# Convolution stage of a decoder layer: one GpSimd add replaced by accumulating transposes, and norm, product and load steps reordered

### Which function is being tuned?

```python
x = x + attn(layernorm(x), Wqkv, bqkv, Wo, bo)
x = x + xattn(ctx, ctx, layernorm(x), ssm_kernel, D, head_dim=8)
x = x + ffn(layernorm(x), gate_w, w1, b1, w2, b2)

def xattn(k, v, q, ssm_kernel, D, head_dim):      # 32 heads of 8 rows, L = 512
    kv = einsum('bhil,bhjl->bijhl', k_, v_)
    y = irfft(rfft(kv, n=2 * L) * rfft(ssm_kernel, n=2 * L))[..., :L]
    out = einsum('bijhl,bhil->bjhl', y + kv * D, q_)
    return out
```

### Which lines change?

- GpSimd's fifth addition (`acc` into slot 5) is gone. TensorE transposes slot 5 and `acc` in turn into the same place of PSUM, the second accumulating onto the first: eight passes instead of four. VectorE's fold into `acc` now waits until TensorE has turned the previous head's.
- VectorE's products of block 0 of head n+1 stand directly behind the fold, ahead of the output addition, its statistics and the low part of head n-2.
- The mean and variance of head n+2's rows are taken at the end of the step. ScalarE's `spreads` and VectorE's `guess` move from the end of a step to the next one: `spreads` behind `kv_hi`, `guess` behind the products of block 1.
- The load of the middle rows is issued one step earlier in the pipeline (head n+3, behind the context load of the same step) instead of at the start of the step that uses them.

```diff
 # sync engine, body(step)
-                if front:
-                    h = sp.snap(front.n)
-                    ge(sp, S["mid_normed"], front.n - 1)
-                    sp.dma_start(mid_rows[front.parity][:], mid_v[bass.ds(h * P, P), :]).then_inc(mid_loaded[front.parity], 16)
                 if tail:
...
                     sp.dma_start(ctx_rows[:], src).then_inc(S["ctx_loaded"], 16)
+                    ge(sp, S["mid_normed"], early.n - 1)
+                    sp.dma_start(mid_rows[early.parity][:], mid_v[bass.ds(h * P, P), :]).then_inc(mid_loaded[early.parity], 16)
 # GpSimd, body(step)
                         if j >= 2:
-                            pool.wait_ge(S["half_summed"], tail.n * 5 + j)
+                            pool.wait_ge(S["half_summed"], tail.n * 4 + j)
                         pool.tensor_tensor(t[:, :, a * P:(a + 1) * P], t[:, :, a * P:(a + 1) * P],
                                            t[:, :, b * P:(b + 1) * P], ALU.add).then_inc(S["half_summed"], 1)
-                    pool.wait_ge(S["half_summed"], tail.n * 5 + 4)
-                    pool.tensor_tensor(t[:, :, 5 * P:6 * P], t[:, :, 5 * P:6 * P], acc[:, :, 0:P],
-                                       ALU.add).then_inc(S["half_summed"], 1)
 # ScalarE, body(step)
                     act.activation(kv_hi[split.parity][:], pairs[split.parity][:], ACT.Copy).then_inc(S["kv_hi_done"], 1)
+                if split or out:
+                    spreads(split, out)
                 if front:
...
                     act.activation(q[:, :, P:KX], src[:, :, 0:64], ACT.Copy).then_inc(S["qT_out"], 1)
-                if front or tail:
-                    spreads(step, front, tail)
 # VectorE, body(step)
-                front, split, conv, tail, out = (step.head(d) for d in (2, 1, 0, -1, -2))
+                front, split, conv, tail, out, last = (step.head(d) for d in (2, 1, 0, -1, -2, -3))
                 if conv:
                     products(conv, 1)
+                if split or out:
+                    guess(step, conv, last)
                 if front:
                     dve.wait_ge(mid_loaded[front.parity], front.k * 16 + 16)
                     norm_stats(front, 0, mid_rows[front.parity][:])
...
                     products(conv, 3)
-                if front:
-                    norm_mean_var(front, 0)
                 if conv:
                     dve.wait_ge(S["terms_done"], conv.n * 4 + 4)
-                    ge(dve, S["half_summed"], conv.n * 5)
+                    ge(dve, S["acc_turned"], conv.n)
                     t = terms[conv.parity][:]
                     dve.tensor_tensor(acc[:], t[:, :, 0:2 * P], t[:, :, 2 * P:4 * P], ALU.add).then_inc(S["acc_folded"], 1)
                     dve.wait_ge(S["acc_folded"], conv.n + 1)
                     dve.tensor_tensor(acc[:, :, 0:P], acc[:, :, 0:P], acc[:, :, P:2 * P], ALU.add).then_inc(S["acc_done"], 1)
+                if split:
+                    products(split, 0)
                 if tail:
...
+                if front:
+                    norm_mean_var(front, 0)
                 if tail:
                     norm_mean_var(tail, 1)
-                if split:
-                    products(split, 0)
-                if front or tail:
-                    guess(step, split, out)
 # TensorE, body(step)
                 if tail:
-                    pe.wait_ge(S["half_summed"], tail.n * 5 + 5)
+                    pe.wait_ge(S["half_summed"], tail.n * 4 + 4)
+                    pe.wait_ge(S["acc_done"], tail.n + 1)
                     ge(pe, S["out_done"], tail.n)
+
                     for k in range(KT):
-                        ins = pe.transpose(out_bank[:, k * P:(k + 1) * P], terms[tail.parity][:, k, 5 * P:6 * P], ident[:])
+                        t = terms[tail.parity][:, k]
+                        for n, rows in enumerate((t[:, 5 * P:6 * P], acc[:, k, 0:P])):
+                            ins = pe.matmul(out_bank[:, k * P:(k + 1) * P], rows, ident[:], start=(n == 0), stop=(n == 1), is_transpose=True)
                     ins.then_inc(S["acc_turned"], 1)
```

More of the change, by code:

```diff
@@ L884, in newton, with spreads @@
                 ins.then_inc(S["shift_done"], 1)
-            def spreads(step, front, tail):
-                if front:
-                    act.wait_ge(stats_chain[0], front.n * 2 + 2)
-                if tail:
-                    act.wait_ge(stats_chain[1], tail.n * 2 + 2)
+            def spreads(split, out):
+                if split:
+                    act.wait_ge(stats_chain[0], split.n * 2 + 2)
+                if out:
+                    act.wait_ge(stats_chain[1], out.n * 2 + 2)
                 act.activation(half_var[:], mean_var[:, :, 1], ACT.Identity, bias=minus_half_eps[:], scale=-0.5)
@@ L970, in norm_mean_var, with guess @@
                 dve.bn_aggr(mean_var[:, w, :], stats[:, w, :]).then_inc(stats_chain[w], 1)
-            def guess(step, split, out):
-                if split:
[L975 to L978, removed]
+            def guess(step, conv, last):
+                if conv:
+                    dve.wait_ge(S["mid_normed"], conv.n + 1)
+                if last:
+                    dve.wait_ge(S["out_normed"], last.n + 1)
+                dve.wait_ge(S["spread_done"], step.n + 2)
                 dve.reciprocal(rstd[:], spread[:]).then_inc(S["guess_done"], 1)
```

### What does the profiler show before the change?

One profiled execution on the slowest core, in us unless ns is written; L12 is line 12 of the kernel. 1 busy time (PEld: TensorE's weight loads), 2 busy tenths in 40 slices (PEclk: granted clock), 3 DMA queues, 4 the chain that ended last, 5 costly groups with the idle time before them and its releaser, 6 DMA issues.

```text
span 2748.6 us, 42534 instructions
## 1 busy us (share of the span) xinstructions
PE 2520.4 (92%) x14600; PEld 2126.4 (77%) x14600; DVE 1193.1 (43%) x2201; ACT 1147.1 (42%) x2835; POOL 751.9 (27%) x707
## 2 busy tenths in 40 slices
PE   6989999999995788888699999999999999999998
PEld 5777777777774777777588888888888888888887
DVE  4656666666644888888431221212221222112221
ACT  3666566666655566665332222222222222222222
POOL 2333333433322888888000000000380000000000
PEclk8999999999988999999799999999999999999999
DMA  6456565565642344444440111011240111101100
GB/s 139 80 92 101 88 100 92 94 108 88 106 72 81 125 155 154 155 155 139 157 144 33 62 62 62 8 54 62 92 138 1 62 62 62 49 14 62 62 16 16
DMA packets 129939, 233.64 MB, mean 85 GB/s; under 512 B 12312, under 2 KB 20792, under 8 KB 129824
## 3 DMA queue, kind: packets, MB, share of 16 engines
q1 hardware_dynamic: 125104, 223.12, 33.2%
q0 software_dynamic: 2560, 8.39, 1.0%
q10 hardware_dynamic: 2160, 0.53, 0.1%
HBM read 131.18 MB, written 50.50 MB: 66 GB/s over the span
## 4 chain that ended last, share of the span: by engine, by line
PE 51%; DMA 0%; DVE 0%; ACT 0%; issue 0%; SPq 0%; DVEq 0%; ACTq 0%
PE moe_bank L742 17%; PE moe_bank L744 17%; PE moe_bank L743 17%; DMA w_stage<-in_w 0%; DVE w_lo L1374 0%; ACT L1318 0%; SPq L1241 0%; SPq L1245 0%; DVE x_rows L1405 0%; ACT w_hi L1304 0%; DVE h_lo L1388 0%; ACT hid L1318 0%; SPq L1233 0%; ACT h_hi L1322 0%; DVE tile_sum L1337 0%
## 5 line engine op out<-in xcount | busy, mean ns | idle before, releaser
L1388 DVE TENSOR_TENSOR h_lo<-hid,h_hi 128x512 fp32r<-128x512 f32 x256 | 182.7, 714 | 1077.9 <-ACT h_hi L1322 1077.9
L1318 ACT ACTIVATE hid<-moe_bank,b_cols 128x512 f32<-128x512 f32 x256 | 176.6, 690 | 1023.2 <-PE moe_bank L744 1023.2
L742 PE MATMUL moe_bank<-z_hi,w_hi 128*128 128x512 f32 x1024 | 399.4, 390 | 3.0 <-DVE w_lo L1374 3.0
L742 PE MATMUL moe_bank<-w_hi,h_hi 128*128 128x512 f32 x1024 | 398.5, 389 | 1.2 <-DVE h_lo L1388 1.2
L743 PE MATMUL moe_bank<-z_lo,w_hi 128*128 128x512 f32 x1024 | 399.3, 390 | 0.0
L744 PE MATMUL moe_bank<-z_hi,w_lo 128*128 128x512 f32 x1024 | 399.1, 390 | 0.0
L744 PE MATMUL moe_bank<-w_hi,h_lo 128*128 128x512 f32 x1024 | 398.4, 389 | 0.0
L743 PE MATMUL moe_bank<-w_lo,h_hi 128*128 128x512 f32 x1024 | 398.3, 389 | 0.0
L742 PE MATMUL conv_y<-kv_hi,taps_hi 128*128 128x320 f32 (+1 forms) x640 | 203.2, 318 | 79.1 <-DVE terms L997 56.8
L461 DVE TENSOR_REDUCE row_max<-attn_bank 128x2 f32<-128x512 f32 (+1 forms) x192 | 132.8, 691 | 271.8 <-PE attn_bank L564 146.2
L742 PEld LDWEIGHTS moe_bank<-z_hi,w_hi 128*128 128x128 f32 x1024 | 192.6, 188 | 43.1 <-issue 3.0
(11 more groups left out here) (180 smaller groups left out, 4884.0 us busy)
## 6 DMA issues: line engine op xcount, KB each, us to landing
q_stack<-r_hi SPq DMA_DIRECT2D x64, 256.0 KB, 7.0
k_stack<-r_hi SPq DMA_DIRECT2D x64, 256.0 KB, 5.8
z_hi<-zT_d SPq DMA_DIRECT2D x16, 1024.0 KB, 7.6
z_lo<-zT_d SPq DMA_DIRECT2D x16, 1024.0 KB, 9.7
x_rows<-x_d SPq DMA_DIRECT2D x16, 1024.0 KB, 8.5
x_in<-in_x SPq DMA_DIRECT2D x16, 512.0 KB, 4.5
q_stack<-r_lo SPq DMA_DIRECT2D x32, 256.0 KB, 8.1
k_stack<-r_lo SPq DMA_DIRECT2D x32, 256.0 KB, 8.0
```

The lines of the kernel that those rows point to most:

```text
L742: pe.matmul(out, lhs[0], rhs[0], start=first, stop=False)
L1318: act.activation(hid[:, j % 2, :], h_bank[j % 4][:], ACT.Gelu_apprx_tanh, bias=b1_cols[:, e, j:j + 1]).then_inc(h_bank_free, 1)
L1388: dve.tensor_tensor(h_lo[:, j % 2, :], hid[:, j % 2, :], h_hi[:, j % 2, :].bitcast(F32), ALU.subtract).then_inc(h_low, 1)
```

### What were the times without the change?

| what | value |
|---|---|
| time, median of 3 runs | 2751.14 us (2747.89 to 2758.91) |
| time of the profiled execution | 2750.25 us |
| its span in the profile | 2748.6 us |
| mean granted TensorE clock | 0.97 |
| busy share of the span | TensorE 92%, VectorE 43%, ScalarE 42%, GpSimd 27% |
| from 1060 to 1110 us, in the convolution stage: busy of 50 us | TensorE 41.30, VectorE 44.47, ScalarE 29.77, GpSimd 41.74 |

### What was predicted before the run?

VectorE was taken to set the 13.52 us step; without its 1.46 us load wait, 12.06 us plus 0.2 us of small waits gives about 12.3 us, 38 us less over 31 steps: 2713 us, between 2704 and 2731.

### Did it help?

New time over old: 0.9832, so faster.

The changed kernel takes 2706.34 us (median of 4 runs, 2702.95 to 2710.13) against 2752.01 us of the kernel before: 0.9832 of it, with a 95% interval of [0.9805, 0.9859]. A second measurement gave 2707.79 against 2748.63 us, 0.9863 [0.9848, 0.9877]. So it is faster by 41 to 46 us, 1.4 to 1.7%.

The account below looks back on a forecast made before the run.

Parts of the forecast that it names:

- The load of the middle rows: VectorE's only regular wait, 1.46 us a step; loading the rows a step earlier removes it.
- GpSimd's slack: GpSimd waits 2.1 us a step for VectorE's fold, so has slack; work drops to 10.4 us, its loop 11.9 us a step.
- The earlier block 0: With the missing fifth addition, VectorE's earlier block 0 products keep the followers below VectorE; alone they would bring little.
- The strongest rival: Spreads moved after VectorE's last work hold back context copies and pairs: 2 us a step, about 2768 us; slower 0.03.
- TensorE's four more passes: They add 0.46 us a step to TensorE's 11.0 us, making 11.5 us, still below VectorE.
- 0.2 us of new small waits: Allowance a step on VectorE's 12.06 us, for the spreads and the fold's wait on the transposes.

### Why was the prediction right, and where it was not?

The main cause: the kernel before was held at 13.5 us a step by at least two loops of about that length, one through GpSimd's additions and low part and VectorE's fold (13.6 us), one through VectorE's products of block 0 and TensorE (13.5 us). The change shortened both at once, and moved the load and the norm steps so that no new wait took their place: 12.20 us a step, 1.32 us less, 40.8 us over 31 steps. Its parts don't add up: each of the four (fifth addition, block 0, norm steps, load), put back alone into the changed kernel, cost 1.13 us a step or more of the 1.32 (13.33 to 13.98 us a step).

**The load of the middle rows.** The prediction took VectorE as what sets the pace, with 12.06 us of its own work and 1.46 us of waiting for the load, and the time of the changed kernel followed from taking the wait away. The sum came out (12.3 us a step forecast, 12.20 measured; 2713 us forecast, 2706 measured), and VectorE's own work is as it was read: in mid-stage, 12.45 us from fold to fold less 0.39 us of waits is 12.06 us. But taking the wait away is not what made the kernel faster: with the early load alone in the kernel before, the step stayed at 13.53 us and the time at 0.9992 [0.9980, 1.0004]. VectorE's wait merely moved to TensorE and ScalarE. The wait for the load was slack that another loop left.

**GpSimd's slack.** This step failed. The fold is VectorE's two additions of slots 0 to 3 of `terms` into `acc`; the low part is GpSimd's subtraction that makes `kv_lo`. The prediction read from GpSimd's 2.1 us of idle time before the fold's release that it had slack, and summed its loop over two steps, through the low part, TensorE's block 0 and VectorE's round, as 11.9 us a step. The loop that binds is shorter and goes at one point through no semaphore: VectorE's fold reads two SBUF operands and stands still while GpSimd reads SBUF. In the kernel before, 21 of 22 folds in mid-stage end 1.07 to 1.10 us behind GpSimd's low part. One round is 0.08 us to GpSimd's start, 5.27 us for four additions, 1.28 us for the fifth, 5.15 us for the low part, small gaps, and 1.8 us to the end of the fold's second addition: 13.62 us in the trace (from 1107.98 to 1121.60 us). Without the fifth addition it is 12.3 us, and in the changed kernel no fold from 950 to 1250 us ends less than 12.28 us behind the one before it. So the pace that the prediction put at 12.3 us, as VectorE's work of 12.06 us and an allowance, has GpSimd's round as its floor, which the prediction had at 10.4 us of work and 11.9 us in a loop; that the two come out alike is luck. With the fifth addition put back into the changed kernel the step was 13.33 us, all 23 folds in mid-stage ended 1.07 to 1.09 us behind the low part, and they took up to 2.9 us instead of 1.22. With only the early load added to the kernel before, all 22 folds ended 1.08 to 1.09 us behind it, 13.63 us apart. With a spare addition on GpSimd that no other engine waited for it was 12.75 us; with a spare fill as long, which reads nothing, 12.23 us. So the removed addition was no mere helper that keeps a follower below VectorE, as the prediction had it: it lay on the path.

The Trainium skill says the same (SBUF — State Buffer, section "SBUF: two separate sides"): VectorE and GpSimd share a pair of SBUF ports under an exclusive lock, held for a whole instruction, and a VectorE instruction with two SBUF inputs contends there only with a GpSimd instruction that reads SBUF. The traces agree with that page on all three points: the held fold ends 1.08 us behind GpSimd, an addition of GpSimd stretched from 1.04 to 2.02 us behind the fold, and the fill didn't hold the fold's first addition, 1.22 to 1.23 us beside it.

**The earlier block 0.** The prediction gave it no price and put TensorE's 2.5 us of waits a step down as slack. For the wait for products, 1.9 of the 2.5 us, that is wrong: it was part of a loop, products of block 0 at the end of VectorE's step, then TensorE's blocks 2 and 3, the products of block 3, the fold and the rest of VectorE's step, 13.6 us in the trace of the kernel before. With only block 0's products put back into the changed kernel the step was 13.39 us; TensorE waited 2.2 us a step for VectorE, and VectorE 1.9 us for TensorE, while no fold was held.

**The strongest rival, that the moved spreads hold up the context copies.** The spreads are ScalarE's three small operations on mean and variance; had they held VectorE up by 2 us a step, the time would have been about 2768 us. It didn't come about: from 950 to 1250 us VectorE has no wait for ScalarE in the list of the changed kernel. The runs show the reverse. With the mean and variance, the spreads and the guess in their old places, and block 0 moved, VectorE waited 0.6 us a step for the spreads and 1.1 us for copies that stood behind them, and the step was 13.55 us. The move of the spreads belongs to the move of block 0, whose products used to cover them; so does the early load: with the load late again in the changed kernel, VectorE's wait for it was 2.6 us, not 1.46, and the kernel took 2762 us, more than before.

**TensorE's four more passes.** Forecast at 0.46 us a step, measured 0.11 us from one pass to the next, 0.44 us for four, on an engine that had room.

**The size.** The prediction allowed 0.2 us of new small waits on top of 12.06 us. VectorE's new wait for TensorE alone is 9.3 / 24 = 0.39 us a step in mid-stage; the average of 12.20 us is lower because it has the end of the stage in it, where the last output addition but one came 10.18 us behind the one before it, and 13.43 us in the kernel before. The difference of the medians was 45.7 us, and 40.8 us when measured again; the steps account for 40.8 us of it; of the 47.3 us between the two profiled executions, 4.4 us fall ahead of the stage that the change touches and are none of its doing.

What stays open: how far the loop through block 0 lies behind the one through GpSimd in the kernel before. The one through GpSimd shows in nearly every fold there; the other is close, as VectorE waits for TensorE in 9 of 22 steps, by up to 0.3 us, but it was shown to hold the step only in the changed kernel with that part put back. The kernel before without the fifth addition, or with block 0 alone moved, was not run. In the changed kernel, 10 of 24 folds still end 1.07 to 1.10 us behind the low part (15 of 24 in a second trace of it), so VectorE's own work and GpSimd's round are about equally long there.

### What carries over to other kernels?

When an engine waits in a tuned pipeline, its wait is not yet a gain: look for other loops of the same length, through each engine in turn, and expect little from a part that shortens only one of them. Judge such a change as a whole: here the early load added alone brought nothing, and each part taken out alone cost nearly the whole gain or more, so neither trial gives a part's share.

An instruction whose duration varies from step to step can hide a wait that no table of waits lists. Compare its end with the ends on the engine beside it: a constant distance points to what it waited for, and a spare instruction there can test it. Where VectorE adds two SBUF tiles, an SBUF-reading GpSimd instruction that is under way is a wait for it.

### What did the runs show of the hardware?

- A VectorE addition of two SBUF tiles, 128 x 1024, takes 1.22 us alone. Started under a GpSimd instruction that reads SBUF, it ends 1.07 to 1.10 us behind that one, however long it has stood (up to 1.7 us), and the profile counts the standing as busy.
- The hold works both ways and by whole instructions: GpSimd's spare addition, 1.04 us when not held, took 2.02 us behind such a fold, and the fold's second addition 1.41 instead of 0.69 us behind that.
- A GpSimd fill, writing only, didn't hold the fold's first addition (1.22 to 1.23 us beside it).
- VectorE's products, with one operand in PSUM and one in SBUF, aren't held: with the norm steps put back, GpSimd's low part ran from 1103.36 to 1108.51 us and VectorE's six products from 1106.66 to 1109.26 us. The first four began under the low part; the last two began behind its end and took 0.54 and 0.28 us, no less than the same products under it (0.55 and 0.28 us).
